# A transformer layer over 32 blocks: the loop over pairs of blocks written out

### What does this kernel compute?

```python
def layer(x, attn_bias, ...):
    q, k, v = split_heads(x @ wq + bq), split_heads(x @ wk + bk), split_heads(x @ wv + bv)
    scores = einsum('bhqd,bhkd->bhqk', q, k) * dh ** -0.5 + attn_bias[:, None]
    ctx = merge_heads(softmax(scores) @ v)
    x = rmsnorm(x + ctx @ wo + bo, alpha1, gamma1)
    ff = silu(x @ w1 + b1) @ w2 + b2
    return rmsnorm(x + ff, alpha2, gamma2)

out = layernorm(x + layer(x, adj, ...))
```

### What was edited?

The loop is replaced by 35 passes in a row on every engine that runs them. The block number is now a Python integer in each, so every count and every address is a constant. The order of the work inside a pass is the same, and so are tiles, semaphores and transfers.

```diff
-        def run(eng, work):
-            for i in range(3):
-                work(i, i % 2, **ahead(i))
-            with eng.Fori(3, NBLK - 2, 2) as i:
-                work(i, 1, **ahead(3))
-                work(i + 1, 0, **ahead(3))
-            for i in range(NBLK - 1, NBLK + 3):
+        def run(work):
+            for i in range(NBLK + 3):
                 work(i, i % 2, **ahead(i))
...
-            run(sp, work)
+            run(work)
...
-            run(pool, work)
+            run(work)
...
-            run(act, work)
+            run(work)
...
-            run(dve, work)
+            run(work)
...
-            run(pe, work)
+            run(work)
```

### What does the profiler show before the change?

One profiled execution on the slowest core, in us unless ns is written; L12 is line 12 of the kernel. 1 busy time (PEld: TensorE's weight loads), 2 busy tenths in 40 slices (PEclk: granted clock), 3 DMA queues, 4 the chain that ended last, 5 costly groups with the idle time before them and its releaser, 6 DMA issues.

```text
span 1832.6 us, 41302 instructions
## 1 busy us (share of the span) xinstructions
PE 1742.8 (95%) x13184; PEld 1689.5 (92%) x13184; DVE 1198.2 (65%) x3062; ACT 1125.0 (61%) x3118; POOL 1052.2 (57%) x1560
## 2 busy tenths in 40 slices
PE   5799999999999999999999999999999999999996
PEld 4799999999999999999999999999999999999986
DVE  5566766666676676666667666666766767666654
ACT  4566656666666566656666566666656656666653
POOL 5756555555565555564665555655565655555553
PEclk8899999999999999999999999999999999999999
DMA  7111111111111101111101111111111111110000
GB/s 191 51 33 33 33 35 41 36 34 33 35 33 42 36 24 38 38 34 36 41 26 33 36 40 36 35 33 35 39 37 36 33 35 33 34 41 27 27 18 27
DMA packets 56109, 70.46 MB, mean 38 GB/s; under 512 B 6160, under 2 KB 55056, under 8 KB 55824
## 3 DMA queue, kind: packets, MB, share of 16 engines
q1 hardware_dynamic: 55824, 67.00, 12.0%
HBM read 54.41 MB, written 12.58 MB: 37 GB/s over the span
## 4 chain that ended last, share of the span: by engine, by line
PE 87%; DVE 6%; issue 3%; ACT 1%; POOL 1%; SPq 1%; DMA 0%; DVEq 0%; POOLq 0%; ACTq 0%
PE psum L949 23%; PE psum L951 23%; PE psum L950 23%; PE psum L1001 6%; PE psum L1018 4%; PE psum L1019 3%; PE psum L987 2%; DVE x L779 2%; PE psum L989 1%; PE psum L991 1%; PE psum L1042 1%; DVE ctx_s L740 1%; DVE pt_l L686 1%; DMA xg<-in_L_gnn_b_dram 0%; DVE x L775 0%
## 5 line engine op out<-in xcount | busy, mean ns | idle before, releaser
L344 POOL TENSOR_SCALAR prob<-prob,rrec 128x256 f32<-128x256 f32 x512 | 284.5, 568 | 264.1 <-DVE rrec L729 260.1
L949 PE MATMUL psum<-x1t_h,w_h 128*128 128x256 f32 x1152 | 334.6, 290 | 4.4 <-ACT sil L560 4.4
L951 PE MATMUL psum<-x1t_h,w_l 128*128 128x256 f32 x1152 | 326.2, 283 | 0.0
L950 PE MATMUL psum<-x1t_l,w_h 128*128 128x256 f32 x1152 | 326.1, 283 | 0.0
L528 ACT ACTIVATE pt_h<-psum 128x512 fp32r<-128x512 f32 x256 | 153.9, 601 | 245.8 <-PE psum L1001 198.4
L401 POOL TENSOR_SCALAR g_h<-sil 128x512 fp32r<-128x512 f32 x192 | 136.3, 710 | 250.4 <-DVE sil L764 237.5
L949 PE MATMUL psum<-w_h,g_h 128*128 128x384 f32 x768 | 266.3, 347 | 1.2 <-DVE g_l L686 1.2
L951 PE MATMUL psum<-w_h,g_l 128*128 128x384 f32 x768 | 257.9, 336 | 0.0
L950 PE MATMUL psum<-w_l,g_h 128*128 128x384 f32 x768 | 257.6, 335 | 0.0
L521 ACT ACTIVATE prob<-prob,nmax 128x256 f32<-128x256 f32 x512 | 255.9, 508 | 0.9
L559 ACT ACTIVATE tnh<-psum,hb 128x256 f32<-128x256 f32 x384 | 182.8, 476 | 90.7 <-PE psum L951 86.1
(11 more groups left out here) (118 smaller groups left out, 5257.1 us busy)
## 6 DMA issues: line engine op xcount, KB each, us to landing
xt_raw<-in_x_t_dram SPq DMA_DIRECT2D x32, 384.0 KB, 3.2
xs<-in_x_dram SPq DMA_DIRECT2D x32, 384.0 KB, 3.1
xg<-in_x_dram SPq DMA_DIRECT2D x32, 384.0 KB, 3.2
out_dram<-x SPq DMA_DIRECT2D x32, 384.0 KB, 2.5
nadj<-in_adj_dram SPq DMA_DIRECT2D x32, 256.0 KB, 2.7
late<-in_L_gnn_w_dram SPq DMA_DIRECT2D x12, 384.0 KB, 3.5
stage<-in_L_gnn_wq_dram SPq DMA_DIRECT2D x1, 576.0 KB, 3.9
stage<-in_L_gnn_wk_dram SPq DMA_DIRECT2D x1, 576.0 KB, 6.8
```

Source lines behind the costliest of these rows:

```text
L344: last = pool.tensor_scalar(part, part, rrec[:, QT * m + q:QT * m + q + 1], 0.0, ALU.mult, ALU.add)
L949: pe.matmul(o, ah, bh, start=start, stop=False)
L950: pe.matmul(o, ah, bl, start=False, stop=False)
L951: return pe.matmul(o, al, bh, start=False, stop=stop)
```

### How fast was the old version?

| | |
|---|---|
| median of 3 runs | 1835.18 us (1832.21 to 1835.49) |
| profiled execution | 1834.41 us; its span 1832.6 us |
| TensorE matmul busy | 1742.8 us (95%) |
| VectorE busy | 1198.2 us (65%) |
| ScalarE busy | 1125.0 us (61%) |
| GpSimd busy | 1052.2 us (57%) |
| chain that ended last | PE 87%, DVE 6%, issue 3% |
| instruction queues q8 and q14 | 2.24 MB and 1.21 MB |

### What was expected?

TensorE was taken as the bound: from block 3 to block 30 the loop took 1493.23 us, 27 passes of 54.39 us are 1468.5 us, saving 24.7 us, so 1811 us was forecast, between 1801 and 1818 us.

### What happened to the run time?

The edit saved 2.5% of the run time.

The changed kernel takes 1788.93 us (1786.60 to 1790.44) where the kernel before takes 1835.12 us: a ratio of 0.9751, 95% interval 0.9734 to 0.9767, or 46 us less.

The account below looks back on a forecast made before the run.

Parts of the forecast that it names:

- TensorE as the bound: Between the transposes of blocks 30 and 31 TensorE is busy for all 53.55 us; savings on other engines don't count by themselves.
- the stall at the loop's return: Ahead of a turn's first transposes TensorE idles, waiting for no engine: 13 gaps, 24.2 us; straight-line code removes the return.
- the strongest way to slower: Instruction fetch in straight-line code, say once per each of 27 passes: 14 more 1.9 us gaps, about 1862 us; slower 0.03.
- the price of the new pass: Each of 27 passes, block 3 to block 30, priced as one without a return: 54.39 us, of which 53.57 busy.
- TensorE's wait for pt_l: Mid-turn, TensorE waits for VectorE, late from one long L779: 14.8 us in 16 waits, expected in both passes of a pair.
- VectorE and GpSimd would keep colliding: Expected to continue between these two engines in the new passes, so the wait for pt_l stays and 54.39 us holds.
- The alternative that the prediction named and set aside: If the wait for pt_l went too, each pass would take 53.55 us and the time would be about 1788 us.

### Why was the prediction wrong?

The prediction took TensorE as the bound, which held: the changed kernel keeps it busy for all 53.55 us of a pass. It foresaw that the stall at the loop's return would go. That held too: 13 gaps of 24.2 us in all before, none now, and with only TensorE put back into the loop all 13 came back (24.4 us). Of the strongest way to slower, a fetch that straight code meets oftener, nothing is seen.

The step that failed is the price of the new pass. The prediction said that TensorE's wait for pt_l, the low part of the attention weights that VectorE makes, about 0.8 us after the first of the two passes of a turn, would show in both passes once the branch was gone, since VectorE and GpSimd would keep colliding; so it priced 27 passes at 54.39 us, those without a return. They take 53.55 us, and 27 x 0.84 = 23 us is the miss (1811 us forecast, 1788.93 us measured). The alternative that the prediction named and set aside, 53.55 us and 1788 us, is what happened. The 14.8 us in 16 waits that it placed inside the turns hold two waits outside the loop, 3.3 us, but its price doesn't rest on them.

The two engines do still collide. What changed is which half of a block is held. In the loop VectorE executed, in the first pass of a turn only, register operations ahead of two additions, which came about 0.09 us late. GpSimd then ran its next four operations first, VectorE's multiplication of the first half stood for 3.27 us, and all that came behind it was late, pt_l by 0.96 us. On time, the first half takes 0.58 us and only the second is held, for 2.27 us. Two runs show that the delay decides this. With VectorE alone written out, and the loop kept on the others, the wait fell from 14.8 to 3.3 us and the kernel took 1815.52 us. With three tiny memsets in the straight code that made VectorE 0.12 us late, it rose to 26.9 us and the kernel took 1809.80 us, near the 1811 us that had been forecast on the assumption that the wait stays. How so small a delay turns the order stays open: the held multiplication starts at the same moment in both kernels (10.40 and 10.41 us after the same transposes), and only the operation ahead of it ends 0.09 us earlier now.

The prediction read the wait as a property of the pass. The profile before already held a sign against it: the long first half stood at the end of the loop's first pass, before the loop had gone back once, and not at the end of its second (0.59 us there), so it belonged to the code of the first pass of a turn, which the change removed.

The main cause of the gain of 46 us is that TensorE's return in the loop is gone. With only TensorE put back into the loop the kernel took 1815.55 us, about 27 us more than written out; with only TensorE written out it took 1808.39 us, about 26 us less than the kernel before. In the kernel before, the 13 passes with a return took 56.25 us and now take 53.55 us: 35 us, of which 24.2 us are the gaps, about 9 us five passes in which the granted clock fell after the gap (0.57 to 0.66 over some 4 us behind it), and 2 us the rest. The other 12 us are the wait for pt_l in 14 passes (54.42 to 53.55 us).

Why the clock fell stays open, and the 9 us belong to the return only in part. Before, it fell after 5 of 13 gaps; in the kernels with TensorE alone in the loop, or VectorE alone written out, there were 13 gaps of about the same length, no wait for pt_l inside a turn, and not one such fall. The length of the gap alone didn't decide: before, it fell after a gap of 1.84 us and not after one of 2.05 us. Whether the wait had to come in addition wasn't tried. By themselves, 13 gaps without a fall cost 13 x 2.15 = 28 us (55.70 against 53.55 us a pass).

How the return makes the gap isn't settled by the runs, but the trace of the kernel before shows where the time goes. Its first return, at the line of the loop (PEldq is TensorE's instruction stream, FUSED_REGOPS the operation that opens the next turn; count, ns, first and last start in us):

```profile
L209 PEldq COMPARE_BRANCH  x1: 4036/4036/4036, 261.7 to 261.7; - x1
...
L209 DVEq COMPARE_BRANCH  x1: 68/68/68, 264.0 to 264.0; - x1
...
L209 DVEq FUSED_REGOPS  x1: 74/74/74, 266.9 to 266.9; - x1
```

The branch itself holds TensorE's stream for 4.04 us. Matmuls that had been issued cover the first half, and the gap of 2.12 us is the other. The packets of the instruction queue q8 bear on it: 137 in every kernel with TensorE in the loop, 105 in those with TensorE written out. The Trainium skill (Runtime: NRT & Kernel Launch, Instruction fetch mechanics) says that a taken branch to a target outside the two pages at hand has to fetch the target's page before the engine can go on. With that rule the trace agrees: 32 fewer packets without 13 returns, and no gap where the code goes straight on. That the branch waited for a fetch is still not shown.

### What carries over to other kernels?

A loop's return on the engine that bounds the kernel is a gap that can be read from the profile: "issue" ahead of the first instruction of a turn, once per return; written out, it went here, and the falls of the clock behind it with it. Register code in a loop wasn't free on the other engines either: where two of them competed for the same moment, a tenth of a microsecond decided which half of VectorE's work was held, for two or three microseconds. Before a wait is priced as lasting, look whether it stands in every pass or only in one kind, and what code that kind has that the change removes.

### What did the hardware show that was not expected?

What a return costs an engine isn't what stands out in its idle time. TensorE stood 1.6 to 2.2 us, while its branch took up to 4.1 us. With TensorE alone written out, VectorE's idle time after its first return was 0.56 us, but from its branch to the next turn it took 2.9 us (268.6 to 271.5 us), most of it behind the held multiplication; ScalarE took 2.4 us (267.6 to 270.0 us), GpSimd 0.3 us (272.6 to 272.9 us). Why GpSimd's is so short isn't shown.

An operation of VectorE on two SBUF tensors can be held not for one operation of GpSimd but for a whole run: 3.27 us instead of 0.58 us, over four of them. VectorE's operations with an input in PSUM kept their time beside GpSimd's work (the sum of the context halves 0.41 to 0.42 us in all passes, the additions 0.53 to 0.56 us). The Trainium skill (SBUF — State Buffer, SBUF: two separate sides) calls the pair of ports that the two engines share an exclusive lock, which whoever starts first holds for the whole instruction, also against a VectorE operation with two SBUF inputs. The trace agrees that one of the two is blocked and the other not slowed: a pair of GpSimd's operations took 1.98 us beside VectorE's held one, and a pair of the same shape 1.99 us where VectorE ran nothing of the kind. But here VectorE stayed blocked over four instructions, not one, and the measurement decides.
